# A window-attention block with its normalisation done by groups, two groups ahead, and its square root by a logarithm seed and a Newton turn

**Profiler page.** One profiled execution on the slowest core, in us unless ns is written; L12 is line 12 of the kernel. 1 busy time (PEld: TensorE's weight loads), 2 busy tenths in 40 slices (PEclk: granted clock), 3 DMA queues, 4 the chain that ended last, 5 costly groups with the idle time before them and its releaser, 6 DMA issues.

```text
span 516.1 us, 21507 instructions
## 1 busy us (share of the span) xinstructions
PE 462.7 (90%) x9630; PEld 352.7 (68%) x9630; DVE 388.9 (75%) x549; ACT 359.0 (70%) x501; POOL 384.4 (74%) x376
## 2 busy tenths in 40 slices
PE   0765799999899999999999999998799999999995
PEld 0533587787788788778788778677566666666664
DVE  2865688899779899879899899894467767666752
ACT  0236488878878878778778778775577777777761
POOL 2648959879969979969969978942288888888830
PEclk9998799999999999999999999999999999999999
DMA  8201424411411411411011011000003303311333
GB/s 162 60 1 31 99 47 96 114 34 25 104 38 30 104 39 28 102 34 37 23 29 40 23 25 41 24 23 3 3 3 84 84 12 74 84 46 40 83 83 83
DMA packets 9986, 27.04 MB, mean 52 GB/s; under 512 B 3368, under 2 KB 3368, under 8 KB 7976
## 3 DMA queue, kind: packets, MB, share of 16 engines
q1 hardware_dynamic: 9896, 25.68, 21.1%
HBM read 9.15 MB, written 8.39 MB: 34 GB/s over the span
## 4 chain that ended last, share of the span: by engine, by line
PE 53%; DVE 17%; POOL 16%; ACT 8%; issue 2%; DMA 2%; SPq 0%; ACTq 0%; DVEq 0%
PE work L693 20%; PE outs L693 10%; POOL probs L367 9%; PE trans L693 8%; PE scores L693 6%; DVE negmax L482 5%; DVE probs L476 4%; POOL stat_rstd L333 4%; PE scores L829 3%; PE trans L789 3%; DVE x L517 3%; DMA params<-in_params 2%; POOL xn L344 2%; DVE x L533 2%; ACT qT L605 2%
## 5 line engine op out<-in xcount | busy, mean ns | idle before, releaser
L367 POOL TENSOR_TENSOR probs<-probs,negmax 128x1024 f32<-128x1024 f32 x64 | 123.9, 1937 | 38.4 <-DVE negmax L482 38.4
L333 POOL TENSOR_TENSOR stat_rstd<-stat_var,minus_half 128x8 f32<-128x8 f32 (+1 forms) x62 | 105.0, 1693 | 5.0
L476 DVE TENSOR_TENSOR probs<-scores,bias 128x1024 f32<-128x1024 f32 x64 | 77.9, 1218 | 32.9 <-PE scores L693 32.9
L638 ACT ACTIVATE probs<-probs 128x1024 f32<-128x1024 f32 x64 | 67.7, 1058 | 50.3 <-POOL probs L367 49.8
L338 POOL TENSOR_TENSOR xn<-x,stat_mean 128x256 f32<-128x256 f32 (+1 forms) x91 | 77.2, 867 | 4.1
L482 DVE TENSOR_REDUCE negmax<-probs 128x16 f32<-128x1024 f32 x64 | 78.1, 1220 | 2.2
L693 PEld LDWEIGHTS work<-params,probs 128*64 128x64 f32 x2048 | 62.2, 138 | 23.5 <-DVE x L570 20.5
L693 PE MATMUL scores<-kX,qT 32*64 32x128 f32 x2048 | 71.5, 276 | 7.2 <-DVE probs L476 4.6
L693 PE MATMUL outs<-vX,probsT 128*64 128x34 f32 x2048 | 72.9, 226 | 5.1 <-ACT probsT L643 4.1
L693 PEld LDWEIGHTS outs<-vX,probsT 128*64 128x64 f32 x2048 | 66.0, 139 | 16.4 <-issue 9.5
L789 PEld LDWEIGHTS trans<-ident,probs 128*128 128x128 f32 x512 | 56.2, 142 | 26.4 <-issue 14.2
(11 more groups left out here) (64 smaller groups left out, 691.7 us busy)
## 6 DMA issues: line engine op xcount, KB each, us to landing
kX<-kT SPq DMA_DIRECT2D x124, 64.0 KB, 2.0
x<-in_x SPq DMA_DIRECT2D x32, 224.0 KB
out<-x SPq DMA_DIRECT2D x28, 224.0 KB
x<-in_x SPq DMA_DIRECT2D x32, 32.0 KB
out<-x SPq DMA_DIRECT2D x28, 32.0 KB
out<-x SPq DMA_DIRECT2D x16, 56.0 KB
params<-in_params SPq DMA_DIRECT2D x1, 741.5 KB, 12.3
out<-x SPq DMA_DIRECT2D x16, 8.0 KB
```

Source lines behind the costliest of these rows:

```text
L333: nc.gpsimd.tensor_tensor(stat_rstd[:, cols], stat_var[:, cols], minus_half[:, cols], ALU.pow).then_inc(ln_rstd, pieces)
L367: nc.gpsimd.tensor_tensor(e, e, top, ALU.add).then_inc(shifted, 1)
L476: nc.vector.tensor_tensor(e[:, :].rearrange("q (u a m) -> q a u m", u=2, a=2), scores[:, :].rearrange("q (a u m) -> q a u m", a=2, u=2), b ...
L638: nc.scalar.activation(probs[n % 4][:, :], probs[n % 4][:, :], ACT.Exp)\
```

**Starting point.**

- time, median of 3 runs: 518.04 us (514.25 to 518.05)
- span of the profiled execution: 516.1 us
- TensorE matmul busy: 462.7 us, 90%
- VectorE busy: 388.9 us, 75%
- GpSimd busy: 384.4 us, 74%
- ScalarE busy: 359.0 us, 70%
- chain that ended last: TensorE 53%, VectorE 17%, GpSimd 16%, ScalarE 8% of the span

**Reference program.**

```python
h = ln(x) * ln1_g + ln1_b                       # over the 64 channels
win = window_partition(roll(h, (-4, -4)), 8)    # 512 windows of 64 tokens
q, k, v = split(win @ qkv_w + qkv_b, 3)         # 4 heads of 16
attn = softmax(q @ k.T * 16 ** -0.5 + bias[head] + mask[window])
out = roll(window_reverse((attn @ v) @ proj_w + proj_b), (4, 4))
x = x + out
h2 = ln(x) * ln2_g + ln2_b
return x + gelu(h2 @ fc1_w + fc1_b) @ fc2_w + fc2_b
```

**Change tried.** The normalisation gets two buffers (`xn`, `stat_rstd`) and is asked for up to 19 steps ahead. Its mean and its inverse root are taken once for a group of 4 pieces; the root is no longer a power on GpSimd but a logarithm and an exponential on ScalarE and one Newton turn of five short operations on GpSimd. (From the third group of the second normalisation on, each piece keeps the power.) The bias addition to x (`add_y_bias`) goes from VectorE to GpSimd. The tasks stand at other half steps, and ScalarE takes the exponential of a step after the tasks' copies and the copy of transposed probabilities. The rows of the first group come in two halves, the wrapped rows from GpSimd's queue. The last attention steps are interleaved with the first pieces of the feed-forward block, and the last two pieces are stored from two queues. The start is reordered to match: the scaling of the weights, the bias sums and the tables of the bias come after the first normalisation, and the matmuls that warm TensorE come first.

```diff
-    tasks = [(1, "QK", 2), (1.5, "V", 1), (3, "QK", 3), (3.5, "V", 2), (5.5, "V", 3)]
+    tasks = [(1, "QK", 2), (2.0, "V", 1), (2.5, "QK", 3), (4.0, "V", 2), (6.0, "V", 3)]
     if not last:
-        tasks += [(2, "XT", 0), (4, "XT", 1), (5, "QK", GI), (7, "QK", GI + 1), (7.5, "V", GI)]
+        tasks += [(3, "XT", 0), (3.5, "XT", 1), (5.5, "QK", GI), (7, "QK", GI + 1), (8.0, "V", GI)]
...
-LN_STEPS = {"sum": (-4, -4, -3, -2), "mean": (-4, None, -3, -2), "centre": (-4, -4, -3, -2),
-            "square": (-2, -1, 0, 1), "square_sum": (-1, 0, 1, 2), "rstd": (-1, 0, 1, 2),
-            "scale": (0, 1, 2, 3)}
-LN_STEPS_FIRST = {"sum": (-1,) * 4, "mean": (-1, None, -1, -1), "centre": (-1,) * 4,
-                  "square": (-1,) * 4, "square_sum": (0,) * 4, "rstd": (0, 0, 1, 1),
-                  "scale": (1, 1, 2, 2)}
+LN_STEPS = {"sum": (-19, -18, -17, -16), "mean": (-16,), "centre": (-15, -14, -13, -12),
+            "square": (-14, -13, -12, -11), "square_sum": (-13, -12, -11, -10), "seed": (-9,),
+            "root": (-8,), "scale": (-8, -7, -6, -5)}
...
+LN_LATE = {"sum": (-2, -1, 0, 1), "mean": (1,), "centre": (2, 3, 3, 4), "square": (3, 3, 4, 4),
+           "square_sum": (3, 4, 4, 5), "root": (4, 5, 5, 6), "scale": (6, 7, 8, 9)}
...
-            load(0)
+            for half in range(2):
+                for dst, src in rows_of(x_d, 0, 2 * WIN * half, 2 * WIN * (half + 1), (UPPER,)):
+                    sp.dma_start(dst, src).then_inc(x0_loaded[half], 16)
...
+                    final = last and i >= PIECES - 2
+                    for src, dst in rows_of(out_d, g, c0, c1, (UPPER,) if final else (UPPER, LOWER)):
...
+            for dst, src in rows_of(x_d, 0, parts=(LOWER,)):
+                nc.gpsimd.dma_start(dst, src).then_inc(x0_wrapped, 16)
...
+            def mean(G):
+                pool.wait_ge(ln_sum, PIECES * (G + 1))
+                if G:
+                    pool.wait_ge(ln_centred, PIECES * G)
+                nc.gpsimd.tensor_tensor(stat_mean[:, :], stat_sum[:, :], one_over_c[:, :], ALU.mult)\
+                  .then_inc(ln_mean, 1)
+                pool.wait_ge(ln_mean, G + 2)
...
+            def turns(G, cols, seeds, turned, gives):
+                nc.gpsimd.tensor_tensor(stat_var[:, cols], stat_sq[:, cols], eps4[:, cols], ALU.add)\
+                  .then_inc(ln_turn, 1)
+                pool.wait_ge(ln_seed, seeds)
+                nc.gpsimd.tensor_tensor(stat_turn[:, cols], stat_seed[:, cols], stat_seed[:, cols], ALU.mult)\
+                  .then_inc(ln_turn, 1)
+                pool.wait_ge(ln_turn, turned + 2)
+                nc.gpsimd.tensor_tensor(stat_turn[:, cols], stat_turn[:, cols], stat_var[:, cols], ALU.mult)\
+                  .then_inc(ln_turn, 1)
+                pool.wait_ge(ln_turn, turned + 3)
+                nc.gpsimd.tensor_tensor(stat_turn[:, cols], three[:, cols], stat_turn[:, cols], ALU.subtract)\
+                  .then_inc(ln_turn, 1)
+                pool.wait_ge(ln_turn, turned + 4)
+                nc.gpsimd.tensor_tensor(stat_rstd[G % 2][:, cols], stat_seed[:, cols], stat_turn[:, cols],
+                                        ALU.mult).then_inc(ln_rstd, gives)
...
+            def root(G):
+                if G >= 2:
+                    pool.wait_ge(xn_ready, PIECES * (G - 1))
+                pool.wait_ge(ln_sq, PIECES * (G + 1))
+                turns(G, slice(0, SIDE), G + 2, 4 * (G + 1), PIECES)
...
+            def add_y_bias(g, half):
+                pool.wait_ge(ln_centred, PIECES * (g + 1))
+                if g == 0:
+                    pool.wait_ge(first_centred, 4)
+                pool.wait_ge(y_bias_made, 1)
+                dst = as_tokens(x[:, g * ROW + half * 2 * PIECE:][:, 0:2 * PIECE])
+                nc.gpsimd.tensor_tensor(dst, dst, y_bias[:, :].unsqueeze(1).to_broadcast([P, 2 * WIN, C]),
+                                        ALU.add).then_inc(y_biased, 1)
             def norm(n):
-                for group, i in ln_at("scale", n):
-                    scale(PIECES * group + i, i)
-                for group, i in ln_at("mean", n):
-                    if group < GROUPS:
-                        a, b = ((0, 2), None, (2, 3), (3, 4))[i]
-                        mean(PIECES * group + b, means_before(group, i), slice(a * WIN, b * WIN))
...
+                for group, i in ln_at("centre", n):
+                    centre_piece(group, i)
+                for group, _ in ln_at("root", n):
+                    root(group)
+                for group, _ in ln_at("mean", n):
+                    mean(group)
                 shift_pair(n)
+                if n % STEPS in Y_BIAS_STEPS:
+                    add_y_bias(n // STEPS, Y_BIAS_STEPS.index(n % STEPS))
+                for group, j in ln_at("scale", n):
+                    scale(group, j)
...
+            def rough_root(cols, seeds):
+                nc.scalar.activation(stat_log[:, cols], stat_sq[:, cols], ACT.Ln, bias=log_eps[:, 0:1],
+                                     scale=2.0 ** -LOG_SHIFT).then_inc(ln_logs, 1)
+                act.wait_ge(ln_logs, seeds)
+                nc.scalar.activation(stat_seed[:, cols], stat_log[:, cols], ACT.Exp, bias=log_back[:, 0:1],
+                                     scale=-0.5).then_inc(ln_seed, 1)
...
+            def seed(G):
+                act.wait_ge(ln_sq, PIECES * (G + 1))
+                act.wait_ge(ln_rstd, PIECES * G)
+                rough_root(slice(0, SIDE), G + 2)
...
+            nc.scalar.preload_act_table_set("natural_log_exp_and_others")
...
-            for n in range(PAIRS + TAIL):
-                if n < PAIRS:
-                    exp(n)
+            for n in range(PAIRS):
+                for kind, of, i in tasks_at(n):
+                    if kind != "Y": take(kind, of, i)
+                for group, _ in ln_at("seed", n):
+                    seed(group)
                 squares_of(n)
-                for kind, of, i in tasks_at(n):
-                    take(kind, of, i)
                 if 0 <= n - TR < PAIRS:
                     copy_trans(n - TR)
-                if 0 <= n - OUT < PAIRS:
-                    copy_oT(n - OUT)
                 for kind, of, i in tasks_at(n + 0.5):
                     if kind != "Y":
                         take(kind, of, i)
+                if n < PAIRS:
+                    exp(n)
+                if 0 <= n - OUT < PAIRS:
+                    copy_oT(n - OUT)
...
+            copy_trans(PAIRS - 1)
+            copy_oT(PAIRS - 3)
             copy_xT2(0)
+            copy_oT(PAIRS - 2)
+            copy_xT2(1)
+            copy_oT(PAIRS - 1)
...
+            for i in (PIECES - 2, PIECES - 1):
+                act.wait_ge(out_ready, S - PIECES + i + 1)
+                for src, dst in rows_of(out_d, GROUPS - 1, WIN * i, WIN * (i + 1), (LOWER,)):
+                    nc.scalar.dma_start(dst, src).then_inc(stored, 16)
...
+            weigh(PAIRS - 2)
+            transpose_probs(PAIRS - 1)
+            transpose_o(PAIRS - 3)
+            transpose_piece(0)
+            weigh(PAIRS - 1)
+            transpose_o(PAIRS - 2)
+            transpose_piece(1)
             pe.wait_ge(w1_ready, 1)
             pe.wait_ge(trans_copied, PAIRS)
-            pe.wait_ge(oT_copied, PAIRS)
```

More of the change, by code:

```diff
@@ L1 @@
 from contextlib import ExitStack
+import math
 import numpy as np
@@ L30 @@
 NEG = -1e9
+LOG_SHIFT = 46
 VW = 2 * (HD + 1)
@@ L98, in tasks_at, with ln_late_at @@
     return [task[1:] for task in TASKS if task[0] == n]
-LN_STEPS = {"sum": (-4, -4, -3, -2), "mean": (-4, None, -3, -2), "centre": (-4, -4, -3, -2),
-            "square": (-2, -1, 0, 1), "square_sum": (-1, 0, 1, 2), "rstd": (-1, 0, 1, 2),
-            "scale": (0, 1, 2, 3)}
-LN_STEPS_FIRST = {"sum": (-1,) * 4, "mean": (-1, None, -1, -1), "centre": (-1,) * 4,
-                  "square": (-1,) * 4, "square_sum": (0,) * 4, "rstd": (0, 0, 1, 1),
-                  "scale": (1, 1, 2, 2)}
+LN_STEPS = {"sum": (-19, -18, -17, -16), "mean": (-16,), "centre": (-15, -14, -13, -12),
+            "square": (-14, -13, -12, -11), "square_sum": (-13, -12, -11, -10), "seed": (-9,),
+            "root": (-8,), "scale": (-8, -7, -6, -5)}
+LN_STEPS_EARLY = {
+    1: {"sum": (-1, -1, -1, -1), "mean": (-1,), "centre": (-1, -1, -1, -1),
+        "square": (0, 0, 0, 0), "square_sum": (0, 0, 0, 0), "seed": (1,), "root": (2,),
+        "scale": (2, 2, 2, 3)},
+    2: {"sum": (2, 2, 3, 3), "mean": (3,), "centre": (4, 4, 5, 5), "square": (5, 5, 6, 6),
+        "square_sum": (6, 6, 7, 7), "seed": (7,), "root": (8,), "scale": (8, 9, 10, 11)}}
+LN_AHEAD = GROUPS + 2
+Y_BIAS_STEPS = (4, 6)
 def ln_at(stage, n):
     found = []
[L115 to L118, removed]
-    return found
+    for group in range(1, LN_AHEAD):
+        early = LN_STEPS_EARLY.get(group)
+        for i, at in enumerate((early or LN_STEPS)[stage]):
+            if n == (at if early else STEPS * group + at):
+                found.append((group, i))
+    return found
```

(121 more changed lines are left out.)

282 lines of the change are left out of this document (134 added, 148 removed).

**Forecast.** TensorE was taken as the attention's limit (busy 279.05 of 300 us), with stalls on top, and was fully busy in the feed-forward stage. 518 - 12 - 3 - 3.5 - 1 gave about 498 us, 489 to 510 in 8 cases of 10.

**After the run.** Run time went down by 2.9%.

The kernel after took 502.18 us (median of 4 runs, 501.78 to 503.7) beside 517.14 us before (also of 4 runs, one more than in the table ahead of the prediction): a ratio of 0.971 with a 95% interval of 0.967 to 0.976. The profiled executions have spans of 516.1 and 499.7 us, 16.4 us apart. Five marks on TensorE split that difference.

A forecast was written before the change was run, and what follows sets the result against it.

The forecast's parts named there:

- 12 us to the attention: Attention stretch: 12 of the 21 us that TensorE idles there were expected back.
- 3 to the drain: Pipeline drain after the attention: feed-forward pieces between its steps give about 3 of 5 us.
- 3.5 to the start: Start: halves and a second queue bring the first sums forward by some 4 us, of which 3.5 are counted.
- 1 to the end: End of the kernel: two store queues give 1 us.
- none to the feed-forward stage: Feed-forward stage: TensorE is busy 100 of 100 us, so normalising earlier cannot shorten it.
- the stalls have one likely source: Attention: GpSimd's score shift (1.94 us) stands behind its power calls (1.69 us each), which stalls TensorE.
- The order on ScalarE: Attention: ScalarE copies the tasks' results before waiting for the exponential, so TensorE's banks come free sooner; no separate size.
- Relief of GpSimd: Attention: 8.3 us a group go, 2 us and two bias additions of about 1.9 us come; net some 2.5 us.
- Asked for a group ahead: Attention: all of the normalisation is requested a group ahead, so no score shift waits for a statistic; no separate size.
- The way to slower: ScalarE: without a shared logarithm-exponential table, two loads a group, 20 us in all, plus bias additions; near 525 us; slower 0.03.

**Why the prediction was right in size, and wrong in its cause and at the start.**

The forecast was 498 us; 502.18 were measured, 0.971 of before. It gave 12 us to the attention, 3 to the drain, 3.5 to the start, 1 to the end and none to the feed-forward stage; the two profiles show 11.0, 2.8, 0.75, 1.9 and 0.0. That the attention came out so near is partly luck, as its cause was another.

**The main cause.** The largest part, 11.0 of 16.4 us, comes from the 64 steps of the attention (first score to last weighing: 323.6 us before, 312.6 after): 4.4 us in the first 24 steps, 4.1 in the 32 steps that follow, where the pipeline is settled and the clock was 1.00 in both profiles, and 2.6 in the last 8. The settled and the last steps gained by the new half steps of the tasks, together with the matching order of a step on TensorE and ScalarE. With these places and this order in the kernel before, its normalisation one group ahead, the bias addition on VectorE, and the root replaced by one multiplication, the settled steps took 153.4 us (157.4 before, 153.3 after) and the last 8 took 41.7 (44.0 and 41.4). With the old places and order put back in the kernel after, and all of the new normalisation kept, they took 155.5 and 45.8 us, and the whole kernel 516.45.

**The step that failed: "the stalls have one likely source", GpSimd's power.** The prediction took the late score shifts for the cause and the new normalisation for the cure. With the power replaced by a multiplication (the inverse root of groups 1 to 7 is left out) and nothing else changed the kernel took 511.74 us, a ratio of 0.989, and gained 2.2 of the 4.1 us in the settled steps and none in the last 8. And with the power put back in the kernel after, spread over four steps, the settled steps took 153.4 us, no longer than without it, though GpSimd was busy 142.3 of them. So the power was half of the settled stalls, and that only with the old places. The other half was that the task for values met the copies of queries and keys in the same two PSUM banks half a step later: from 70 to 340 us TensorE waited 8.8 us for copies of queries before, still 4.9 with the power out, and not at all after the change. A wait chain through four engines (GpSimd, ScalarE's exponential, ScalarE's copies, TensorE) named the first engine in it; cutting its work freed the last by half.

**The order on ScalarE: right as a part, wrong as a cure of its own.** The prediction said that copies ahead of the exponential free TensorE's banks sooner. By itself that order gave a ratio of 0.999, and with the power out too 1.001: with the old places the exponential then stood behind two tasks' copies, and the transposes of the next step waited for it (8.7 us from 70 to 340). With the exponential back at the head of the step the kernel after took 523.23 us, 21 more. The order pays only with the places.

**Relief of GpSimd: there, but what counts is where its work stands.** The prediction's net of 2.5 us a group came from 8.3 us of power and variance, less 2 for five short operations and 3.8 for two bias additions; these measured 8.1 (1.65 + 0.38 us, four times), 1.3 and 4.7, a net of 2.1, so two misses nearly cancelled. With the power put back right ahead of each scaling the kernel after took 560.57 us, since one step of GpSimd then took 6.0 us; spread over four other steps it took 513.38. The latter's loss of 11 us lies almost all (10.4) in the first 24 steps.

**"Asked for a group ahead" is not what pays where the root is short.** With a multiplication for the root, one group of lead and the new places the settled steps were as fast (153.4 us) as with two groups of lead. Whether the second group is needed to carry the power is not shown, as the power with the new places was run with two groups only.

**The first 24 steps: cause open.** Their 4.4 us are no evidence for any one part. In the profile of the kernel before TensorE waited once 2.73 us for a copy of transposed probabilities, until 58.37 us, and the clock was at its lower level from 58 to 64 us; with only the power out, with only the exponential last, and with both, these steps took 117.1, 118.3 and 119.0 us beside 122.2, with neither that wait nor that drop, although the last two gained nothing behind.

**The start, 3.5 us forecast, gave nothing that can be told from scatter.** Two steps failed here. In the traces of the kernel before and of four variants of it the first score began at 32.66 to 34.91 us, in those of the kernel after and of four variants at 33.83 to 34.44. The prediction brought the first sums forward by some 4 us; they came 1.35 us sooner (10.08 against 11.43). And what was won did not reach the first score: the first transposes of rows started at 19.63 instead of 25.47 us, but two things gave most of these 5.8 us back. The sums of the biases, which before ran from 15.95 to 20.7 us while TensorE had nothing else to do, now stand between the first and second transposes of rows, from 21.18 to 26.0 us. And the clock was at its lower level (see the last section), so that the first queries and keys took 3.26 us instead of 1.94. What each of the two cost is not shown, as this is read from the traces and no run tried another order.

**The drain and the end.** The drain (last weighing to the second piece's first feed-forward matmul) gave 2.8 us for 3, the end 1.9 for 1. At the end, SyncE was issuing stores until 3.73 us after VectorE's last addition before, and 1.71 us after it now (507.98 + 6.61 against 510.86; 492.79 + 5.25 against 496.33), 2.0 us less, which accounts for the 1.9. The Trainium skill, "Trainium Kernel Development and Optimization", section Key Constraints, says that issuing transfers from several engines saves only the sequencer's issue time; the trace agrees, as the 2.0 us of issue time account for the whole gain.

**The way to slower did not come.** It supposed that logarithm and exponential need two table loads a group. ScalarE loaded a table twice in the whole kernel, 1283 ns each, at the start and ahead of the feed-forward stage, as before. The Trainium skill, "ScalarE: Activation LUTs", section "Table sets: the hidden batching unit", lists one set with both functions, and the trace agrees.

**What to carry to other kernels.**

When a chain of waits runs through several engines, relief of the engine named at its head may give only a part: try the cheap single edits, and expect that a good order of one engine is only good with the matching places on the others. Compare a settled part with the same number of matmuls and the same clock in both traces: here the first steps moved by 3 to 4 us with edits that did nothing behind them. Tasks that share a pair of banks want enough other work of the first engine between them to cover the copies out of the banks; here it was 3.3 us instead of 1.3, with the matching order. And work brought forward at the start has to be followed to the first product that counts, as what it overtakes is then in its way.

**What the runs showed of the hardware.**

**TensorE's granted clock.** After the change the warming matmuls ran from 6.6 to 14.3 us, then TensorE idled for 5.33 us until the first rows were scaled; from 18 to 29 us the clock was about half of full, 1.2 of 2.4 GHz (window, length, busy of the engines, then the granted clock, DMA share and GB/s):

```profile
14.00:18.00 4.00, 0.30 (x1) 0.00 (x0) 3.72 (x8) 2.39 (x5) 0.73 (x5) 1.00 0.52 122
18.00:22.00 4.00, 2.37 (x12) 2.37 (x12) 2.42 (x5) 0.98 (x3) 2.42 (x8) 0.51 0.07 25
22.00:26.00 4.00, 4.00 (x19) 3.94 (x19) 3.96 (x10) 0.66 (x1) 0.00 (x0) 0.50 0.00 0
...
29.00:32.30 3.30, 3.27 (x9) 0.94 (x9) 0.00 (x0) 0.25 (x3) 3.18 (x6) 0.58 0.00 0
```

Before, the clock was 1.00 from 14 to 40 us. It fell later, in the first steps of the attention: from 52 to 58 us TensorE was busy 3.64 us, and behind that the clock was at the lower level:

```profile
52.00:58.00 6.00, 3.64 (x74) 3.19 (x70) 5.90 (x7) 2.67 (x3) 6.00 (x4) 0.99 0.73 170
58.00:64.00 6.00, 5.63 (x49) 3.96 (x50) 2.68 (x5) 2.64 (x4) 5.49 (x7) 0.50 0.09 23
```

The same loss met the old drain in other runs: in four of the five traces with that drain (all but that of the kernel before) the first feed-forward matmuls took 1.97 to 2.08 us instead of 1.13, the clock over the drain was 0.74 to 0.86 instead of 1.00, and the drain took 12.3 to 13.3 us instead of the 10.9 of the profile before; the new drain took 8.1 us in all five traces that have it. So interleaving the drain is worth 4.2 to 5.2 us beside those four, not only the 2.8 of the two profiles.
